# Second attention layer: three operands turned by DMA instead of by TensorE transposes

### Which function is being tuned?

```python
x = x + attn_a(layernorm(x))
x = x + ffn(layernorm(x))
x = x + attn_b(layernorm(x))      # the stage that is changed
x = x + ffn(layernorm(x))

def attn_b(x):                    # 16 heads, DK = 64, M = 128 features, chunks of 128 tokens
    Q, K, V = heads(Wq, bq), heads(Wk, bk), heads(Wv, bv)
    qf, kf = phi(Q), phi(K)       # exp(u - sq) / sqrt(M) + 1e-6, u = einsum(x, proj)
    kv = einsum('bhncm,bhncd->bhnmd', kf, vc)
    S_prev, z_prev = exclusive cumulative sums of kv and of kf.sum(axis=3) over the chunks
    A = einsum('bhncm,bhnem->bhnce', qf, kf) * tril
    out = (qf @ S_prev + A @ vc) / (qf @ z_prev + A.sum(-1) + EPS)
    return out @ Wo.T + bo
```

### What does the change do?

The transposes of TensorE and the ScalarE copies behind them are replaced by `dma_start_transpose` from SBUF to SBUF, all issued from ScalarE's program: two of 128x1024 for `xln` per group, four for `kfT` (two per chunk) and two for `ob`. To make the source of a key turn contiguous, `kfT` is laid out by chunk, then head. In the last group the turn of the first input tile of the feed-forward moves from SyncE's queue to ScalarE's. The first two turns wait for all turns of the feed-forward before; that one's last output block no longer has the TensorE transposes ahead of it. The waits of TensorE for PSUM banks that the transposes held are moved to their new neighbours.

```diff
 def x_turn(e, n):
     e.wait_ge(S["a_xc"], n + 1)
+    if n == 17:
+        e.wait_ge(S["d_ob"], 256)
+        e.wait_ge(S["d_xt"], 272)
...
-    def b_transposes(e, t):
-        e.wait_ge(S["a_bln"], t + 1)
-        for i in range(8):
-            m = e.transpose(yb16[t % 2][:, 128 * i:128 * i + 128],
-                            g["xln"][:, 1024 * (t % 2) + 128 * i:1024 * (t % 2) + 128 * i + 128], ident[:])
-        m.then_inc(S["p_bxt"], 1)
...
-                for k in range(3):
+                for k in range(4):
                     output_block(n - 1, k)
-                if last and f == 0:
-                    e.wait_ge(S["v_res"], 32)
-                    b_transposes(e, 0)
-                    b_transposes(e, 1)
-                output_block(n - 1, 3)
...
             if b == 0:
-                e.wait_ge(S["a_bxt"], 2 * gq + 2)
+                e.wait_ge(S["d_bx0"], 16 * gq + 16)
+                e.wait_ge(S["d_bx1"], 16 * gq + 16)
...
         def output(c):
-            e.wait_ge(S["a_ot"], c + 1)
+            e.wait_ge(S["d_ob"], 16 * c + 16)
...
         def states(c):
-            e.wait_ge(S["a_kf"], 2 * c + 2)
+            e.wait_ge(S["d_kf0"], 16 * c + 16)
+            e.wait_ge(S["d_kf1"], 16 * c + 16)
...
+        def b_turn(t):
+            e.wait_ge(S["a_bln"], t + 1)
             if t >= 2:
                 e.wait_ge(S["p_bv"], 4 * (t // 2))
-            e.activation(xnT[:].rearrange("p (a q) -> p a q", q=256)[:, :, 128 * (t % 2):128 * (t % 2) + 128],
-                         yb16[t % 2].rearrange("p (a q) -> p a q", q=128), Act.Identity, bias=0.0,
-                         scale=1.0).then_inc(S["a_bxt"], 1)
+            e.dma_start_transpose(
+                out=xnT[:].rearrange("p (a q) -> p a q", q=256)[:, :, 128 * (t % 2):128 * (t % 2) + 128],
+                in_=g["xln"][:, 1024 * (t % 2):1024 * (t % 2) + 1024]).then_inc(S["d_bx%d" % (t % 2)], 16)
...
+        def kf_turn(c):
+            if c % 2 == 0:
+                e.wait_ge(S["v_f"], 2 * c + 4)
+            if c:
+                e.wait_ge(S["p_kv"], 3 * c)
             for r in range(2):
+                e.dma_start_transpose(
+                    out=kf[:, 1024 * r:1024 * r + 1024].rearrange("p (h t) -> p h t", t=128),
+                    in_=kfT[:, 2048 * (c % 2) + 1024 * r:2048 * (c % 2) + 1024 * r + 1024]).then_inc(S["d_kf%d" % r], 16)
...
+        def o_turn(c):
+            e.wait_ge(S["v_nd"], 3 * c + 3)
             if c:
                 e.wait_ge(S["p_bo"], 2 * c)
-            e.activation(obT[:], obt_bank, Act.Identity, bias=0.0, scale=1.0).then_inc(S["a_ot"], 1)
+            e.dma_start_transpose(out=obT[:].rearrange("p (a t) -> p a t", t=128), in_=ob[:]).then_inc(S["d_ob"], 16)
...
             if gg >= 0:
-                kf_evac(c)
+                kf_turn(c)
                 if gg < 7:
-                    for b in range(4):
-                        qk_evac(gg + 1, b)
+                    qk_evac(gg + 1, 0)
+                    qk_evac(gg + 1, 1)
+                    kf_turn(c + 1)
+                    qk_evac(gg + 1, 2)
+                    qk_evac(gg + 1, 3)
                     if gg < 6:
                         norm(c + 4)
-                    kf_evac(c + 1)
+                    o_turn(c)
...
                 else:
                     e.wait_ge(S["p_bv"], 32)
                     x_quant(e, 16)
                     x_whole(e, 16)
-                o_evac(c)
...
+                    x_turn(e, 16)
+                    o_turn(c)
+                o_turn(c + 1)
             if gg < 7:
                 for j in range(5):
                     features(gg + 1, j)
                 if gg < 6:
-                    x_evac(c + 4)
-                    x_evac(c + 5)
+                    b_turn(c + 4)
+                    b_turn(c + 5)
                 for j in range(5, 8):
                     features(gg + 1, j)
```

More of the change, by code:

```diff
@@ L121 @@
         "v_hq", "a_hc", "d_ht0", "d_ht1", "d_ht2", "d_ht3", "p_m2", "p_hb", "g_b2", "v_m2",
-        "d_bc", "d_bv", "d_bi0", "d_bi1", "d_br0", "d_br1", "d_bs0", "d_bs1", "v_bc", "v_bvar", "g_bstd", "v_bln", "a_bln", "p_bxt", "a_bxt",
-        "p_qk", "a_qk", "a_qsq", "v_ksq", "p_uf", "a_uf", "v_f", "p_kt", "a_kf", "p_at", "v_am", "p_ot", "a_ot",
+        "d_bc", "d_bv", "d_bi0", "d_bi1", "d_br0", "d_br1", "d_bs0", "d_bs1", "v_bc", "v_bvar", "g_bstd", "v_bln", "a_bln", "d_bx0", "d_bx1",
+        "p_qk", "a_qk", "a_qsq", "v_ksq", "p_uf", "a_uf", "v_f", "d_kf0", "d_kf1", "p_at", "v_am", "d_ob",
         "p_bv", "v_vc", "g_bo", "p_bo", "v_bo", "p_nd", "v_nd", "p_kv", "v_kv", "v_s16"]
@@ L160, in build @@
     yb32 = (pb[6][:], pbf[:].bitcast(F32))
-    obt_bank = pb[1][:].bitcast(BF16)
     def kvb(j):
@@ L388, in attn_b_dma @@
                 e.dma_start(out=xs(0), in_=r3v[:, 0, :]).then_inc(S["d_xl0"], 16)
-            if gg == 7:
-                x_turn(e, 16)
             store(2 * gg)
@@ L739, in values @@
                 if t == 0:
-                    e.wait_ge(S["a_bxt"], 2 - half)
+                    e.wait_ge(S["v_res"], 32)
                 elif t % 2:
@@ L758, in output @@
                     e.wait_ge(S["v_kv"], 3 * c + 4 + half)
-                elif c < 13:
-                    e.wait_ge(S["a_bxt"], c + 5 - half)
                 else:
@@ L766, in output @@
                 m.then_inc(S["p_bo"], 1)
[L768 to L780, removed]
         def scores(c, q):
@@ L795, in scores @@
             for i in range(4):
-                o = 256 * (4 * q + i) + 128 * ci
-                m = e.matmul(pb[q % 3][:, 128 * i:128 * i + 128], kfT[:, o:o + 128], qfT[:, o:o + 128],
+                o, ok = 256 * (4 * q + i) + 128 * ci, 128 * (4 * q + i) + 2048 * ci
+                m = e.matmul(pb[q % 3][:, 128 * i:128 * i + 128], kfT[:, ok:ok + 128], qfT[:, o:o + 128],
                              start=True, stop=True)
@@ L818, in states @@
         def states(c):
-            e.wait_ge(S["a_kf"], 2 * c + 2)
+            e.wait_ge(S["d_kf0"], 16 * c + 16)
+            e.wait_ge(S["d_kf1"], 16 * c + 16)
             e.wait_ge(S["v_am"], 4 * c + 4)
+            if c == 0:
+                e.wait_ge(S["v_vc"], 4)
+            elif c % 2:
+                e.wait_ge(S["v_kv"], 3 * c)
+            else:
+                e.wait_ge(S["v_bo"], 2 * c)
             for j, (h0, h1) in enumerate(NDH):
@@ L825, in states @@
                 m.then_inc(S["p_kv"], 1)
[L827 to L838, removed]
         e.wait_ge(S["d_bw"], 512)
@@ L848, in attn_b_tensor @@
                     scores(c, q)
-                key_transposes(c)
                 scores(c, 3)
@@ L860, in attn_b_tensor @@
                     scores(c + 1, q)
-                if gg < 7:
-                    key_transposes(c + 1)
                 scores(c + 1, 3)
@@ L869, in attn_b_tensor @@
                     states(c + 1)
-                ob_transposes(c)
                 if gg < 7:
@@ L874, in attn_b_tensor @@
                 output(c)
-                ob_transposes(c + 1)
             if gg < 7:
@@ L883, in attn_b_tensor @@
                 features(gg + 1, 4)
[L884 to L888, removed]
                 for j in range(5, 8):
@@ L1065, in norm @@
             if t >= 2:
-                e.wait_ge(S["p_bxt"], t - 1)
+                e.wait_ge(S["d_bx%d" % (t % 2)], 16 * (t // 2))
             else:
@@ L1070, in norm @@
                          bias=gx[:, o + 16:o + 17], scale=gx[:, o + 15:o + 16]).then_inc(S["a_bln"], 1)
-        def x_evac(t):
-            e.wait_ge(S["p_bxt"], t + 1)
+        def b_turn(t):
+            e.wait_ge(S["a_bln"], t + 1)
             if t >= 2:
                 e.wait_ge(S["p_bv"], 4 * (t // 2))
-            e.activation(xnT[:].rearrange("p (a q) -> p a q", q=256)[:, :, 128 * (t % 2):128 * (t % 2) + 128],
-                         yb16[t % 2].rearrange("p (a q) -> p a q", q=128), Act.Identity, bias=0.0,
-                         scale=1.0).then_inc(S["a_bxt"], 1)
+            e.dma_start_transpose(
+                out=xnT[:].rearrange("p (a q) -> p a q", q=256)[:, :, 128 * (t % 2):128 * (t % 2) + 128],
+                in_=g["xln"][:, 1024 * (t % 2):1024 * (t % 2) + 1024]).then_inc(S["d_bx%d" % (t % 2)], 16)
         def qk_evac(gq, b):
@@ L1093, in features @@
             for p in (0, 1):
-                fT = qfT if j < 4 else kfT
                 q = j % 4
-                e.wait_ge(S["p_uf"], 16 * gq + 2 * j + 2)
[L1097 to L1101, removed]
-            for r in range(2):
[L1103 to L1110, removed]
+                if j < 4:
+                    o = qfT[:, 1024 * q:1024 * q + 1024].rearrange("p (k h t) -> p k h t", h=2, t=256)[:, :, p, :]
+                    u = pb[PAIR[j % 3][p]][:].rearrange("p (k t) -> p k t", t=256)
+                else:
+                    o = kfT[:].rearrange("p (c h t) -> p h c t", c=2, t=128)[:, 4 * q + p:4 * q + p + 3:2, :, :]
+                    u = pb[PAIR[j % 3][p]][:].rearrange("p (k c t) -> p k c t", c=2, t=128)
```

(25 more changed lines are left out.)

### Where does the old version spend its time?

One profiled execution on the slowest core, in us unless ns is written; L12 is line 12 of the kernel. 1 busy time (PEld: TensorE's weight loads), 2 busy tenths in 40 slices (PEclk: granted clock), 3 DMA queues, 4 the chain that ended last, 5 costly groups with the idle time before them and its releaser, 6 DMA issues.

```text
span 1763.2 us, 28982 instructions; the slowest of 8 cores (1747.7 to 1763.2 us)
## 1 busy us (share of the span) xinstructions
PE 1542.6 (87%) x9764; PEld 853.0 (48%) x9764; DVE 1190.2 (68%) x2119; ACT 1009.4 (57%) x1360; POOL 244.9 (14%) x272
## 2 busy tenths in 40 slices
PE   3387886766799999999987999999979999999998
PEld 2265564544244444444445666666644444444443
DVE  4276788866787877778733555555667777877773
ACT  4286787766456555465535666666535546555453
POOL 1000001000121222212100111111112111111110
PEclk9688998978899999999998999999989999999999
DMA  9997557544245554553333111121323334242423
GB/s 172 245 305 229 188 168 232 186 146 177 84 91 116 105 122 100 127 106 97 61 87 96 49 70 69 70 71 61 133 85 78 69 93 97 66 108 60 102 43 90
DMA packets 227106, 205.09 MB, mean 116 GB/s; under 512 B 174976, under 2 KB 175232, under 8 KB 226960
## 3 DMA queue, kind: packets, MB, share of 16 engines
q1 hardware_dynamic: 214736, 174.39, 35.2%
q0 software_dynamic: 12224, 28.84, 8.1%
HBM read 147.09 MB, written 31.46 MB: 101 GB/s over the span
## 4 chain that ended last, share of the span: by engine, by line
PE 64%; DVE 15%; DMA 8%; issue 7%; ACT 4%; SPq 1%; POOL 1%; DVEq 1%; ACTq 0%; POOLq 0%
PE pb L647 22%; PE pb L660 21%; PE pb L705 5%; DMA warena<-wr_t 3%; PE pbf L746 2%; DVE sa L1284 2%; PE pbf L764 2%; PE pb L746 2%; PE pb L571 1%; DMA w<-w_t 1%; PE pb L531 1%; PE pb L764 1%; PE pb L730 1%; DMA r_hbm<-xt 1%; PE pbf L571 1%
## 5 line engine op out<-in xcount | busy, mean ns | idle before, releaser
L647 PE MATMUL pb<-w,xqT 128*128 128x512 fp8e4 x2048 | 453.5, 382 | 14.3 <-DVE hbuf L1444 11.5
L660 PE MATMUL pb<-w,hqT 128*128 128x512 fp8e4 x2048 | 449.1, 380 | 4.0 <-DVE xt L1429 4.0
L647 PEld LDWEIGHTS pb<-w,xqT 128*128 128x128 bf16 x2048 | 199.6, 98 | 265.8 <-issue 34.5
L660 PEld LDWEIGHTS pb<-w,hqT 128*128 128x128 bf16 x2048 | 200.5, 98 | 247.3 <-issue 7.2
L1039 ACT ACTIVATE hbuf<-hbuf 128x1024 f32<-128x1024 f32 x128 | 135.1, 1056 | 291.6 <-DVE hbuf L1444 287.7
L1033 ACT ACTIVATE hq<-hq,cst 128x1024 bf16<-128x1024 f16 x128 | 136.6, 1137 | 64.8 <-DVE hq L1477 64.8
L1044 ACT ACTIVATE sqjunk<-hbuf 128x1024 fp8e4<-128x1024 f32 x128 | 135.3, 1057 | 12.0 <-ACT hbuf L1039 0.4
L1444 DVE SCALAR_TENSOR_TENSOR hbuf<-pb,warena 128x512 f32<-128x512 f32 x128 | 93.8, 747 | 54.2 <-PE pb L647 50.8
L1444 DVE SCALAR_TENSOR_TENSOR hbuf<-pb,fx,b1r 128x512 f32<-128x512 f32 x128 | 93.8, 747 | 49.6 <-PE pb L647 46.8
L705 PE MATMUL pb<-xnT,warena 128*128 128x256 bf16 x1024 | 119.1, 276 | 5.1 <-ACT kT L1085 5.0
L705 PEld LDWEIGHTS pb<-xnT,warena 128*128 128x128 bf16 x1024 | 99.8, 99 | 18.1 <-issue 5.5
(11 more groups left out here) (238 smaller groups left out, 2294.7 us busy)
## 6 DMA issues: line engine op xcount, KB each, us to landing
w<-w_t SPq DMA_DIRECT2D x32, 1024.0 KB, 17.1
xt<-r_hbm SPq DMA_DIRECT2D x53, 512.0 KB, 4.4
w<-w_t SPq DMA_DIRECT2D x34, 512.0 KB, 6.6
r_hbm<-xt SPq DMA_DIRECT2D x25, 512.0 KB, 3.0
stage<-w_t SPq DMA_DIRECT2D x22, 512.0 KB, 5.8
y<-xt SPq DMA_DIRECT2D x16, 512.0 KB, 3.3
r_hbm<-xt POOLq DMA_DIRECT2D x8, 512.0 KB, 6.0
xt<-x POOLq DMA_DIRECT2D x8, 512.0 KB, 9.2
```

The costliest lines, as they stand in the source:

```text
L647: m = e.matmul(pb[cb % 4][:], xqT[n % 2][:, 128 * ic:128 * ic + 128], W8[:, 4096 * cb + 512 * ic:4096 * cb + 512 * ic + 512], start=(ic == ...
L660: m = e.matmul(pb[4 + oh][:], hqT[:, 128 * hc:128 * hc + 128], W8[:, o:o + 512], start=(hc == 0), stop=(hc == 31))
```

### What were the times without the change?

| | |
|---|---|
| time, median of 3 (range) | 1764.07 us (1763.79 to 1765.56) |
| profiled execution: its time, span of its slowest core | 1764.29 us, 1763.2 us |
| TensorE busy, weight loads | 1542.6 us (87%), 853.0 us |
| VectorE, ScalarE, GpSimd busy | 1190.2, 1009.4, 244.9 us |
| granted clock of TensorE, mean of this core | 0.947 |
| second attention layer: first Q projection to last output projection | 923.27 to about 1301 us |
| TensorE, ScalarE, VectorE busy in 1150 to 1200 us | 46.75, 29.62, 28.81 us of 50 |
| DMA share in the same 50 us | 0.22 |

### Faster or slower?

New time over old: 1.0041, so close to no change.

The changed kernel takes 1771.31 us (median of 5, 1771.11 to 1772.87) against 1764.07 us: the ratio is 1.0041 with a 95% interval of 1.003 to 1.0052. It is slower by 7.2 us; 19 us less was forecast. In some executions of the later measurements the cores of one die ran at a lower granted clock and took over 1.5% longer; the medians include them, the ratios leave them out.

The account below looks back on a forecast made before the run. TensorE was taken to set the pace in the second attention layer, busy 46.75 of 50 us. The terms -25 + 6 + 3 - 3 = -19 us gave 1745 us, range 1731 to 1763 us.

Parts of the forecast that it names:

- At the start the feed-forward's last output block no longer waits for the norm: 3 us back.: Start of the stage: the feed-forward's last output block stops waiting for the norm, which saves 3 us.
- The key and output batches come off TensorE's list: about 3.6 us a group, 25 us.: Seven groups: key batches 1.8 us, output batches 0.9, a 0.36 bank wait and some 0.6 of output-copy waits go.
- The output part: Each group: two output transpose batches (0.9 us) and the some 0.6 us waits for the copied output go.
- the input part gains nothing: Normed input, each group: two 1.02 us ScalarE copies become two 1.36 us DMA issues; no gain, up to 0.7 us lost.
- the eight issues that the forecast finds room for elsewhere: ScalarE outside the normed-input part: eight DMA issues of 1.36 us replace eight copies of 1.02 us, and it has room.
- "I take off 0.8 us a group": Key turns in the groups: a store and loads of 512 KB start in the same microseconds; 6 us lost in all.
- At the end the output turns are exposed: some 1.5 us more each, 3 us.: End of the stage: each last output projection waits for a turn instead of eight transposes and a copy; 3 us lost.
- The rival that I named: Every group: key turns some 4 us later, exponentials 0.7 us later, over 3.6 us lost; about 1770 us; slower: chance 0.15.

### Why was the prediction wrong?

**Main cause.** The change made the start and the end of the stage longer by 8.1 and 5.7 us (means of the cores in the profiled executions), and its seven steady groups of 256 tokens returned only 3.3 us. At the start the first two turns (DMA transposes) of the normed input fly with a store and four loads of 512 KB; the second lands 14.8 us after issue instead of 3.2, and TensorE waits 17.6 us. With nothing changed but the bulk transfers held back until the turns had landed, the kernel took 1761.31 us (0.9991 of the kernel before) instead of 1771.31 (1.0041). With the last two outputs also turned by TensorE again it took 1757.87 us (0.9971).

**"At the start the feed-forward's last output block no longer waits for the norm: 3 us back."** This step failed, and its sign with it. The wait did go, but it had covered the norm: TensorE now finished that block at 917 us and then had nothing until the turns landed, at 934.7. The forecast has no term for these two turns, and nothing covers them. Nor did the trace of the kernel before show the traffic there: its DMA was almost idle from 918 to 926 us (share 0.00 and 0.05), because the last residual was late. With the block no longer behind the transposes, that residual came 7.4 us earlier and released the last store and the loads onto the turns. Forecast -3 us, measured +8.1 and then -1.8 us in the stretch behind.

**The key and output batches come off TensorE's list: about 3.6 us a group, 25 us.** This step failed too: the seven groups returned 3.3 us. The gain was too large even without any disturbance: where bulk transfers were kept off the key turns, the five of 40 groups without a late turn or a fallen clock took 42.38 us against 44.50, so some 2.1 us was to be had. The first pair of key batches (0.9 us, with its 0.36 us wait) stood between scores and a projection that waits for VectorE's masks, and VectorE adds the residual of the chunk before ahead of them: before and after, the first mask starts 0.97 us after the first scores. There the transposes had only filled a wait. With 32 useless transposes a group put back, 12.3 us of work in seven groups, the groups grew by just 1.4 us. The output part was right: some 1.5 us forecast, 1.73 measured behind the states (the matmuls that read the turned keys) of the group's second, odd chunk. That the input part gains nothing was right too; TensorE's wait for the floored keys grew from 0.65 to 1.9 us in its place. (Of the eight issues that the forecast finds room for elsewhere, two are these; that leaves six, and changes nothing in the sum.)

**"I take off 0.8 us a group" for late key turns.** The place was right and the term was too small and too simple. The even chunk's states start 7.18 us after the first mask, not 5.89: 1.29 us later. Two things hold them at nearly the same time. In 9 of 40 groups the second key turn lands late beside bulk transfers (in one the pair holds ScalarE's queue 3.34 us, TensorE waits 0.95 us). In 27 TensorE's granted clock falls: in one it is at 0.50 (1.2 GHz) after TensorE has waited 1.90 us for the keys and 0.96 us for a mask, and a projection takes 5.03 instead of 3.65 us. Each covers the other, which the runs show: with useless work put back the clock fell in only one group and 32 of 40 waited for the turn; with the transfers kept off the turns the clock fell in 35, and the states still started at 7.22 us. In the odd chunk a pair holds ScalarE's queue 2.6 to 4.5 us and delays its next copies (in one group 4.05 us, after which TensorE waited 1.50 us for `qT`); in the mean that uses up what the second key pair gains (6.33 against 6.34 us; 5.99 with the transfers spaced). The clock was in no term of the forecast.

**At the end the output turns are exposed: some 1.5 us more each, 3 us.** Mechanism right, size off: measured +5.7 us. The last output turn landed 4.8 us after issue instead of 3.3, TensorE idled 5.17 us, and its clock fell, so that the last projection took 5.96 instead of 3.45 us. With the last two outputs turned by TensorE again, the stretch fell from 29.0 to 24.9 us.

**The other side.** The rival that I named, key turns landing 4 us late in every group, gave a time near the measured one (1770 us) for another reason: late key turns and the fallen clock together cost 1.3 us a group, not over 3.6, and the loss lay where the stage begins and ends.

The Trainium skill, page "DMA: Bandwidth & Descriptors", section "Queues, rings and completion order", says that ScalarE's and SyncE's queues each have a ring on the same 16 DMA engines, and that an engine with work on several rings takes turns between them packet by packet. The runs agree with it as far as they go: beside each other the second turn on one queue landed after 14.8 us instead of 3.2, and three of the four 512 KB loads on the other after 12.6 to 14.7 us, where the four took 6.7 to 9.4 us in the kernel before. No run shows the order of the packets.

What stays open: why 14.8 us and not less, and which of the transfers it takes, as all were held together and no run varied their number; why the clock fell after the same waits in some groups and not in others; and whether the change with start and end mended could reach 42.4 us in all groups, since no kernel here had both the clock and the turns in order without extra work on TensorE.

### What carries over to other kernels?

Before TensorE work is moved to the DMA, look at each place where it stands: if another engine ends the next wait, the work was free, and taking it away only turns it into idle time, after which the clock for what follows can be lower (here in 27 of 40 groups). Take the landing time of a DMA turn from the busiest microseconds that it will meet, and hold bulk transfers back where a chain has nothing to cover it: holding them until two turns had landed took the ratio from 1.0041 to 0.9991 here, some 9 us. Look for traffic that the change itself moves there: a DMA that is idle at that place in the trace before says nothing if the change releases transfers earlier. At the first and last step of a pipelined stage keep the short path (transposes on TensorE), even if the steady part goes over to the DMA.

### What did the runs show of the hardware that was not expected?

- A DMA turn of 128x1024 bf16 (0.26 MB) landed after 3.1 to 3.4 us with the bulk transfers held back, and up to 15.1 us beside them. The packets of all 63 turns on ScalarE's queue took 5.7% of 16 engines' span, 0.057 x 1770.1 / 63 = 1.6 us of all 16 for each, or 164 GB/s. The Trainium skill, page "Advanced Engine Details and Errata", section "X-Bar Transpose (TRN2)", expects 350 to 400 GB/s; these small turns, most of them beside other traffic, do not reach that.
- Issuing a pair of turns held ScalarE's queue 2.6 to 2.7 us in the shortest cases (the first pair with the bulk transfers held back took 2.69), and up to 4.8 us beside bulk transfers; ScalarE's next instructions waited behind it.
- The granted clock fell to 0.50 after two waits of 1.90 and 0.96 us with 12 short matmuls between them, and came back some 3 us later; in another group of the same core, after 1.91 and 0.96 us, it stayed at 1.00. In the kernel before, whose waits there were 0.65 and 0.36 us, it stayed at 1.00 over 1010 to 1230 us on all eight cores.
